# Negative softmax maximum kept in fp32r and turned by one-pass products, with the steps around it moved a tile earlier

### Which function is being tuned?

```python
xn, ln_lat = layer_norm(x, g1, b1), layer_norm(latents, g2, b2)
q = ln_lat @ Wq
k, v = jnp.split(jnp.concatenate([xn, ln_lat], axis=1) @ Wkv, 2, axis=-1)   # 16 heads of 64
weight = jnp.einsum('bhld,bhnd->bhln', q * scale, k * scale)
weight = jnp.where(full_mask[:, None, None, :], weight, neg)
weight = jax.nn.softmax(weight.astype(jnp.float32), axis=-1)
out = jnp.einsum('bhln,bhnd->bhld', weight, v)      # then heads joined, @ Wout
```

### What was edited?

`nm` becomes an fp32r tile, which rounds the negative maximum when VectorE writes it, and the identity gets an fp32r copy, made by ScalarE at the start; the four products of "mT" have fp32r operands. In a pass "lat" comes ahead of the 16 "max" steps, and `nm` is reduced behind the last of these. For passes 1 to 3 "mT" stands at tile 10 where it stood at 11, the steps ahead of it are spread over one tile less, and the two row steps stand at tiles 11 and 12 where they stood at 12 and 13.

```diff
--- before.py
+++ after.py
@@ -84,8 +84,8 @@
 
 def pass_steps(k):
     keys = [("key", 0, HELD)] if k == 0 else []
-    return ([("Q", k, i) for i in range(2)] + keys + [("max", k, i) for i in range(4 * QH)]
-            + [("lat", k, 0), ("mT", k, 0)])
+    return ([("Q", k, i) for i in range(2)] + keys + [("lat", k, 0)] + [("max", k, i) for i in range(4 * QH)]
+            + [("mT", k, 0)])
 
 
 GAP = 2
@@ -104,7 +104,7 @@
         if k:
             slots[1] += todo[:2]
             todo = todo[2:]
-        first, last = (4 if k else 1), 11
+        first, last = (4 if k else 1), 10
         for j, step in enumerate(todo[:-1]):
             slots[first + j * (last - first) // len(todo[:-1])].append(step)
         slots[last].append(todo[-1])
@@ -136,7 +136,7 @@
 MX_ORDER += [("y", NQ - 1, 0), ("y", NQ - 1, 1)]
 MX_NUMBER = {step: n for n, step in enumerate(MX_ORDER)}
 
-ROW_SLOTS = (12, 13)
+ROW_SLOTS = (11, 12)
 LEAD = 3
 
 
@@ -240,7 +240,8 @@
         Qh = sb("Qh", [P, 2, QH, 2, P], F32R)
         Ql = sb("Ql", [P, 2, QH, 2, P], F32R)
         mxs = sb("mxs", [P, QH, 5])
-        nm = sb("nm", [P, QH])
+        nm = sb("nm", [P, QH], F32R)
+        identr = sb("identr", [P, P], F32R)
         qrow = sb("qrow", [1, QH, 2, P])
         low_row = sb("low_row", [1, 2, QH, P])
         junk = sb("junk", [P, MXB, 512], BF16)
@@ -550,8 +551,10 @@
                     mx_wait_done(pe, ("q", 0, 1))
                 if name == "Q" and i == 0:
                     tl_wait_done(pe, setup_fill("wk", k))
-                if name == "max" and i == 0:
+                if name == "lat":
                     mx_wait_done(pe, ("Q", k, 1))
+                if name == "lat" and k == 0:
+                    mx_wait_done(pe, ("key", 0, CT // 4))
                 if name == "max" and i < HELD and k == 0:
                     pe.wait_ge(k_th, i + 1)
                 if name == "max" and i == HELD and k == 0:
@@ -560,6 +563,7 @@
                     pe.wait_ge(s_oc, k + 1 + (i if k == NQ - 1 else 0))
                 if name == "mT":
                     pe.wait_ge(m_nm, k + 1)
+                    pe.wait_ge(c_id, 2)
                 if name != "y" or k < NQ - 1:
                     mx_start(n)
                 if name == "key":
@@ -596,7 +600,7 @@
                 elif name == "mT":
 
                     for hh in range(QH):
-                        last = mm(mx[0:1, P * hh:P * hh + P], nm[:, hh:hh + 1], ident)
+                        last = mm(mx[0:1, P * hh:P * hh + P], nm[:, hh:hh + 1], identr[:, :])
                 else:
                     if k < NQ - 1:
                         outputs(step, 1)
@@ -1015,6 +1019,7 @@
             exp_set()
             act.wait_ge(d_con, 16)
             act.copy(conb[:, :], con[:, 0:P + R]).then_inc(c_id, 1)
+            act.copy(identr[:, :], ident).then_inc(c_id, 1)
             for step in LATENT_STEPS[:-2]:
                 mx_step(step)
             for step in QUERY_FILLS:
@@ -1240,12 +1245,14 @@
                     mx_read(dve, step)
                     mx_done(dve.tensor_tensor_reduce(junk[:, MX_NUMBER[step] % MXB, :], mx[:, :], maskrow[:, 512 * c:512 * c + 512],
                                                      1.0, -3.0e38, ALU.add, ALU.max, mxs[:, hh, c:c + 1]), step)
+                    if i < 4 * QH - 1:
+                        return
+                    mx_wait_done(dve, step)
+                    mx_wait_done(dve, ("lat", k, 0))
+                    dve.tensor_reduce(nm[:, :], mxs[:, :, :], AX.X, ALU.max, negate=True).then_inc(m_nm, 1)
                 elif name == "lat":
                     mx_read(dve, step)
                     mx_done(dve.tensor_reduce(mxs[:, :, 4], mx[:, :].rearrange("p (h k) -> p h k", h=QH), AX.X, ALU.max), step)
-                    mx_wait_done(dve, step)
-                    mx_wait_done(dve, ("max", k, 4 * QH - 1))
-                    dve.tensor_reduce(nm[:, :], mxs[:, :, :], AX.X, ALU.max, negate=True).then_inc(m_nm, 1)
                 elif name == "mT":
                     mx_read(dve, step)
```

### Where does the old version spend its time?

The page is one execution under the profiler, slowest core; times in us unless marked ns, Lnnn a source line. Parts: engine busy times, 40 slices in busy tenths (PEclk is TensorE's granted clock), DMA queues, the critical chain, the costliest instruction groups (busy, mean ns, idle before and its releaser), DMA issues.

```text
span 254.7 us, 3956 instructions; the slowest of 8 cores (252.0 to 254.7 us)
## 1 busy us (share of the span) xinstructions
PE 230.9 (91%) x1377; PEld 166.3 (65%) x1377; DVE 183.5 (72%) x455; ACT 143.5 (56%) x263; POOL 72.1 (28%) x75
## 2 busy tenths in 40 slices
PE   7398987699999999989999989998989999888994
PEld 2277756478776888658887678865548738454394
DVE  4088879387789799799998899965535753685554
ACT  2337655987779866678765878862452251243020
POOL 4023270342754232473323834620000000000200
PEclk9869999999999999999999999999999999999999
DMA  6988804000000000000830000003000000000000
GB/s 110 219 250 229 270 11 158 1 0 0 3 0 0 3 3 0 1 0 0 252 101 1 0 3 0 1 0 95 0 3 0 3 0 1 0 3 0 0 3 5
DMA packets 6819, 11.00 MB, mean 43 GB/s; under 512 B 752, under 2 KB 4496, under 8 KB 6544
## 3 DMA queue, kind: packets, MB, share of 16 engines
q1 hardware_dynamic: 6368, 10.11, 14.8%
q10 hardware_dynamic: 432, 0.64, 0.9%
HBM read 10.72 MB, written 0.03 MB: 42 GB/s over the span
## 4 chain that ended last, share of the span: by engine, by line
PE 61%; DVE 20%; ACT 8%; DMA 4%; issue 3%; POOL 2%; ACTq 0%; DVEq 0%
PE mx L461 20%; PE ps_o L461 19%; PE ps_s L461 15%; PE setup L461 5%; DVE probl L394 4%; DMA arena<-in_Wq 4%; POOL probl L394 2%; ACT prob L985 2%; ACT probh L991 1%; ACT wvo L933 1%; DVE w2q L1171 1%; DVE tern L1156 1%; DVE w2q L1179 1%; DVE arena L1477 1%; POOL lrs L1592 1%
## 5 line engine op out<-in xcount | busy, mean ns | idle before, releaser
L394 POOL TENSOR_TENSOR probl<-prob,probh 128x512 fp32r<-128x512 f32 x33 | 52.1, 1578 | 74.3 <-ACT probh L991 74.1
L985 ACT ACTIVATE prob<-ps_s,maskb 128x512 f32<-128x512 f32 x68 | 46.8, 689 | 11.5 <-PE ps_s L461 8.1
L991 ACT CAST probh<-prob 128x512 fp32r<-128x512 f32 x68 | 42.2, 621 | 17.7 <-PE ps_o L461 15.5
L1241 DVE CUSTOM_DVE_ANT_0 junk<-mx,maskrow 128x512 bf16<-128x512 f32 x64 | 41.5, 687 | 5.1 <-PE mx L461 4.9
L394 DVE TENSOR_TENSOR probl<-prob,probh 128x512 fp32r<-128x512 f32 x35 | 29.5, 846 | 10.5 <-ACT probh L991 10.3
L461 PE MATMUL ps_o<-warm 128*128 128x512 bf16 x124 | 34.5, 398 | 1.5 <-POOL warm L1562 1.5
L461 PE MATMUL ps_s<-Ql,xTh 128*128 128x512 f32 x68 | 27.6, 406 | 3.0 <-ACT prob L985 2.1
L461 PE MATMUL mx<-xTh,Qh 128*128 128x512 f32 (+1 forms) x80 | 26.8, 386 | 1.3 <-DVE Ql L1234 0.9
L461 PE MATMUL ps_o<-probl,xh 128*128 128x512 f32 x64 | 26.6, 416 | 1.0 <-DVE probl L394 0.9
L461 PE MATMUL ps_s<-Qh,xTl 128*128 128x512 f32 x68 | 27.0, 396 | 0.0
L461 PE MATMUL ps_s<-Qh,xTh 128*128 128x512 f32 x68 | 26.8, 394 | 0.0
(11 more groups left out here) (298 smaller groups left out, 373.5 us busy)
## 6 DMA issues: line engine op xcount, KB each, us to landing
w2q<-in_w SPq DMA_DIRECT2D x1, 1152.0 KB, 13.9
arena<-in_Wkv SPq DMA_DIRECT2D x2, 512.0 KB, 11.4
xf<-in_ctx SPq DMA_DIRECT2D x2, 512.0 KB, 12.0
xf<-in_ctxT SPq DMA_DIRECT2D x1, 1024.0 KB, 5.8
wkT<-in_ctx SPq DMA_DIRECT2D x1, 1024.0 KB, 6.7
wsq<-in_squares SPq DMA_DIRECT2D x1, 648.0 KB, 10.0
prob<-in_swiglu_out SPq DMA_DIRECT2D x1, 576.0 KB, 4.8
arena<-in_Wq ACTq DMA_DIRECT2D x1, 512.0 KB, 9.9
```

What stands on the lines that cost most here:

```text
L394: eng.tensor_tensor(probl[:, n % 3, :], prob[:, n % 3, :], probh[:, n % 3, :].bitcast(F32), ALU.subtract).then_inc(s_pl[low_engine(n)], 1)
L985: act.activation(prob[:, n % 3, :], ps_s[n % 2][:, :], ACT.Exp, bias=maskb[:, i:i + 1]).then_inc(s_exp, 1)
L991: act.copy(probh[:, n % 3, :], prob[:, n % 3, :]).then_inc(s_ph, 1)
L1241: mx_done(dve.tensor_tensor_reduce(junk[:, MX_NUMBER[step] % MXB, :], mx[:, :], maskrow[:, 512 * c:512 * c + 512], 1.0, -3.0e38, ALU.add, ...
```

### What were the times without the change?

| what | value |
|---|---|
| time, median of 3 (lowest, highest) | 258.26 us (256.58, 258.33) |
| the profiled execution | 256.44 us |
| its span on the slowest core | 254.7 us |
| PE busy | 230.9 us (91%) |
| PEld busy | 166.3 us (65%) |
| DVE busy | 183.5 us (72%) |
| ACT busy | 143.5 us (56%) |
| POOL busy | 72.1 us (28%) |
| chain that ended last: PE, DVE, ACT, DMA | 61%, 20%, 8%, 4% |

### What was predicted before the run?

TensorE was taken to set the pace of the four passes, with VectorE close and fuller in 106 to 115 us. Savings of 1.4 + 0.6 + 1.1 less 0.4 made 2.7 us off 258.26: 255.6 us, range 253.8 to 257.9.

### Faster or slower?

New time over old: 0.9846, so faster.

The changed kernel took 253.44 us (median of four, 252.76 to 254.13) against 258.11 us (256.58 to 258.33): ratio 0.9846, 95% interval 0.9808 to 0.9884, about 4.0 us (3.0 to 5.0) faster.

The account below looks back on a forecast made before the run.

Parts of the forecast that it names:

- the one-pass turn saves time in three passes: Turn of the negative maximum on busy TensorE: four matmuls for eight save 0.47 us in each of three turns, 1.4 us.
- the saving could be added to the rest: Whole kernel: the turn's 1.4 us counted as its own term in the sum 1.4 + 0.6 + 1.1 - 0.4.
- the latents' reduction leaves the opening's chain for 0.6 us: Opening: the latents' reduction, 0.69 us behind the last maximum, moves ahead of the maxima and leaves the chain, saving 0.6 us.
- the four-pass turn's saving is hidden in the opening: Opening: the shorter turn gains nothing there, because VectorE splits held keys for 1.28 us beside it.
- earlier row steps end the waits for the query rows, 1.1 us over three passes: Row steps a slot earlier end TensorE's query-row waits, such as 0.52 us, and start ternary work sooner: 1.1 us saved.
- denser maxima cost 0.4 us: Second and third precomputed passes: 17 steps in six slots, not seven; VectorE leads by 0.15 us, costing 0.4 us in all.
- the way to the slower side: Denser slots: VectorE falls behind, each turn stalls TensorE 1.5 us more, GpSimd's low parts slow; 261.0 us, slower given 0.07.

### Why the prediction had the direction right and the size too small

The four passes, 0 to 3, have 17 tiles each. Beside the tiles of a pass the query rows of the next are prepared: TensorE turns the negative maximum into a row (the turn), VectorE adds that row to a query row and splits the sum in two row steps, and TensorE takes up the split rows at the end of the pass.

The main cause of the measured outcome, 253.44 us where 258.11 us was the time before, is two things together. The turn costs TensorE 0.24 us instead of 0.97 in each of the three passes that prepare a next one. And the turn and the row steps stand a tile earlier, so that the split query rows are ready when TensorE comes for them and the saved time isn't given back as a wait. Of the passes' 120.55 us the change takes 3.65. The one-pass turn alone took 0.55 and the earlier places alone (with the latents' step first) 1.43, so 1.67 us come only from having both.

- **That the one-pass turn saves time in three passes** was right; its size, 0.47 us each and 1.4 us in all, was too small. It was taken from the lengths of groups of pipelined products (1.03 us for the turn, 0.56 for four one-pass products), and such a length runs on past the start of the next product. From start to next start the turn fell from 0.97 to 0.24 us, 0.73 each and 2.2 us in three. The four one-pass products taken as the measure, the latents', took 0.40 us that way, so they were also dearer than the turn's own four. With the four-pass turn put back into the changed kernel 2.2 us came back. The Trainium skill, "FP8 and Floating Point Precision", section "TensorE Precision Notes", has true fp32 as four passes through the array; the trace agrees, 0.97 against 0.24 us being a factor of 4.0.
- **That the saving could be added to the rest** as a term of its own was wrong. With the turn alone changed, the tile with the turn fell by 0.81 us in pass 0, but waits of 0.44 and 1.15 us for the query rows followed, and the three passes together gained 0.55 us. The sum held only because the change moved the places too.
- **That the latents' reduction leaves the opening's chain for 0.6 us** was the step that failed. From the first copy of query rows to the first negative maximum the opening took 17.74 us before and 17.73 after. The reduction of 0.68 us now stands at 27.05 us, ahead of the maxima, where VectorE was nearly full (5.40 of 6.00 us between 26 and 32 us in the kernel before), and everything behind it came later by as much as was saved at the end: the first maximum comes 5.16 us after that copy where it came after 4.56. With the latents' step put back behind the maxima the opening took 17.72 us. Work moved from the end of a full chain to its start is still in the chain.
- **That the four-pass turn's saving is hidden in the opening** was right: beside the turn at 40.45 us VectorE splits held keys from 40.31 us for 1.28 us, and adds the rows only then.
- **That earlier row steps end the waits for the query rows, 1.1 us over three passes**, was right as to the waits. At tile 14, from its first product with the values to that of tile 15, TensorE's time fell from 1.84, 2.14 and 1.80 us in the three passes to 1.40, 1.62 and 1.41, that is by 1.35 us. But it was not the row steps' place that did most of it. With the row steps put back to tiles 12 and 13 in the changed kernel only 0.7 us came back. With them alone moved in the kernel before 0.46 us was gained: VectorE's ternary work in pass 0 began no sooner (23.12 us into the passes for 23.14), and waits for low parts of the probabilities took the rest, 1.09 us for 0.60 behind pass 0 and a new one of 0.40 in pass 2. With the whole change that ternary work began after 21.74 us. The turn's own move from tile 11 to 10 was worth 1.6 us, with a one-pass turn and the row steps at 11 and 12 both times (118.50 to 116.90 us; the order of the latents' step is at most 0.1 of it). The prediction gave that move no gain, only a cost.
- **That denser maxima cost 0.4 us** was about right. From tile 3 to the product behind the four-pass turn, pass 1 took 16.76 us and the same tiles now take 16.13, that is 0.63 less where the turn alone gives 0.73; in pass 2 it was 16.75 and is 16.37. So the denser tiles cost 0.10 and 0.35 us. The turn's wait for the maximum grew from 0.25 to 0.30 and 0.48 us, which is in these figures. VectorE did not fall behind further, so the way to the slower side, stalls of 1.5 us at each turn, did not come.

So the sum of 2.7 us held one term that was nothing (0.6), one that was 0.8 too small, and put down to the row steps' place what the turn's own place brought in large part. That the total came no further off is in part luck, as the 0.6 too much and the 0.8 too little nearly cancel. The 253.44 us lie just under the range of 253.8 to 257.9. Of the 4.0 us that the whole time shows, 3.65 are found in the passes; the rest is within the interval of the ratio.

What stays open: that copies held up beside GpSimd make the rows late with the turn alone is read from the alignment in that run's trace, where each copy took 1.09 and 1.12 us longer than before and the waits were 0.44 and 1.15 us. Being held up is not enough by itself. In the changed kernel the second copy took 1.51 us in passes 0 and 2, and in pass 1 the subtractions behind the copies took 1.68 and 1.81 us for 0.68; there the steps begin early enough, and no product names a wait for the query rows. No run took the GpSimd work away from beside them.

### What carries over to other kernels?

A saving on one engine pays only as far as the chain that follows it through another engine keeps up: look for the next consumer of the result and the wait that would take the saving up, and move the chain's start along with it. Cost pipelined products from start to next start, not by the length of their group. And work moved from the end of a chain to its front gains nothing where the front is as full as the end.

### What did the runs show of the hardware?

A VectorE copy of one partition (512 elements, fp32 to fp32r, in SBUF) took 0.41 us alone and 1.50 us when a GpSimd subtraction of 128 by 512, the low part of the probabilities, had begun just before it: it began 0.07 us after GpSimd and ended 0.27 us after GpSimd's 1.30 us were over. In the other order the copy kept its 0.41 us and the GpSimd low part, begun as the copy's follower started, took 1.84 us. The first of these held without exception: of the 384 such copies in the passes (eight kernels, eight cores, six each), the 112 that began while a GpSimd low part was running took 1.50 to 1.54 us, and the 272 others 0.41. VectorE's subtraction behind the copy, 1x512 as well, took 0.68 us, and 1.66 to 1.83 us in the 70 cases in which GpSimd had begun first. So an alignment of a few tenths of a us decides, and shortening the turn by 0.7 us changed it. The Trainium skill, "SBUF — State Buffer", section "Who interferes with whom", says that VectorE and GpSimd have a port pair in common, that a copy or cast of VectorE may take it, and that whichever starts first holds it for its whole instruction; the traces agree, with 1.50 us against 0.41.
